# Two bias rows stored once per partition, and 13 filler matmuls instead of 16 ahead of the transpositions, on a tile of ones from VectorE

## The edit

The host now stores bv and bo as 128 equal rows (128 x 512 f32), and each is loaded as such; before, one row of 512 in HBM was read 128 times by a broadcast access pattern. The bytes that land in SBUF are the same. VectorE writes the tile of ones as its first instruction, in place of GpSimd, and the fillers multiply this tile instead of the identity; TensorE waits for it at its start, and for the identity only ahead of the first transposition. The fillers are 12 and 1 instead of 13 and 3.

```diff
-FIRST_FILL = (13, 3)
+FIRST_FILL = (12, 1)
...
+        absum_ready = sem("absum_ready")
...
-            sp.dma_start(bv_sb[:], bv.partition_broadcast(P)).then_inc(bv_loaded, 16)
+            sp.dma_start(bv_sb[:], bv).then_inc(bv_loaded, 16)
...
-            sp.dma_start(bo_sb[:], bo.partition_broadcast(P)).then_inc(bo_loaded, 16)
+            sp.dma_start(bo_sb[:], bo).then_inc(bo_loaded, 16)
...
-                pool.memset(absum[:], 0.0).then_inc(ones_ready, 1)
-                pool.memset(ones[:], 1.0).then_inc(ones_ready, 1)
+                pool.memset(absum[:], 0.0).then_inc(absum_ready, 1)
...
-                    a.wait_ge(ones_ready, 1)
+                    a.wait_ge(absum_ready, 1)
...
+            dve.memset(ones[:], 1.0).then_inc(ones_ready, 1)
             for kind, *x in DVE_PLAN:
                 work[kind](*x)
...
                 for _ in range(FIRST_FILL[n]):
-                    mm(ps[:, FILL_BANK, 0:P], ident[:], ident[:], start=True, stop=True)
+                    mm(ps[:, FILL_BANK, 0:P], ones[:], ones[:], start=True, stop=True)
 
             def x_transposed(n):
+                if n == 0:
+                    pe.wait_ge(ident_ready, 2)
                 pe.wait_ge(xn_ready, n + 1)
...
-                pe.wait_ge(ones_ready, 2)
                 open_place(("wsum", m))
...
-            pe.wait_ge(ident_ready, 2)
+            pe.wait_ge(ones_ready, 1)
             for kind, *x in PE_PLAN:
                 work[kind](*x)
...
+    rows = lambda b: np.ascontiguousarray(np.broadcast_to(np.asarray(b), (P, D)))
...
-        "wv": lay(t(L0_attn_Wv), HALVES), "bv": np.asarray(L0_attn_bv), "wo": t(L0_attn_Wo),
-        "bo": np.asarray(L0_attn_bo), "wg": t(L0_ffn_w_gate), "wu": t(L0_ffn_w_up), "wd": t(L0_ffn_w_down),
+        "wv": lay(t(L0_attn_Wv), HALVES), "bv": rows(L0_attn_bv), "wo": t(L0_attn_Wo),
+        "bo": rows(L0_attn_bo), "wg": t(L0_ffn_w_gate), "wu": t(L0_ffn_w_up), "wd": t(L0_ffn_w_down),
```

## The computation

```python
# x (4, 512, 512), 32 heads of 16, FFN width 1376, all f32
def attn(x, Wq, bq, Wk, bk, Wv, bv, Wo, bo):
    q, k, v = (heads(x @ W.T + b) for W, b in ((Wq, bq), (Wk, bk), (Wv, bv)))
    scores = where(causal, einsum('bhqd,bhkd->bhqk', q, k) / sqrt(16), -inf)
    return merge(einsum('bhqk,bhkd->bhqd', softmax(scores), v)) @ Wo.T + bo

def bitlinear(x, w):
    scale = mean(abs(w))
    return x @ (round(clip(w / (scale + 1e-5), -1, 1)) * scale).T

def ffn(h, w_gate, w_up, w_down):
    return bitlinear(bitlinear(h, w_gate) * bitlinear(h, w_up), w_down)

x = x + attn(layernorm(x), ...)
x = x + ffn(layernorm(x), ...)
```

## Where the time went without the edit

| what | before |
|---|---|
| time, median | 131.34 us |
| time, lowest | 131.12 us |
| the profiled execution: its own time | 130.98 us |
| its span, slowest core | 128.8 us |
| spans of cores 0 to 7 | 128.8, 127.8, 128.7, 128.5, 128.8, 127.8, 127.8, 127.7 us |
| granted TensorE clock, each core | 0.999 to 1.000 |
| PE busy (matmul) | 121.0 us, 94% |
| DVE busy | 80.5 us, 62% |
| ACT busy | 77.8 us, 60% |
| POOL busy | 55.7 us, 43% |
| bv_sb load, 256 KB | 7.4 us from issue to landing |
| bo_sb load, 256 KB | 23.3 us from issue to landing |

### Profiler output for the unedited kernel

The page is one execution under the profiler, slowest core; times in us unless marked ns, Lnnn a source line. Parts: engine busy times, 40 slices in busy tenths (PEclk is TensorE's granted clock), DMA queues, the critical chain, the costliest instruction groups (busy, mean ns, idle before and its releaser), DMA issues.

```text
span 128.8 us, 3966 instructions; the slowest of 8 cores (127.7 to 128.8 us)
## 1 busy us (share of the span) xinstructions
PE 121.0 (94%) x1592; PEld 97.5 (76%) x1592; DVE 80.5 (62%) x265; ACT 77.8 (60%) x130; POOL 55.7 (43%) x107
## 2 busy tenths in 40 slices
PE   4989999999999999999699999999999999999991
PEld 4978879868688866767676975678896398999770
DVE  0720799455769999969772997999921474222022
ACT  4031242799499968889786897782696124663200
POOL 7410120070059437594109948791174560732320
PEclk9999999999999999999999999999999999999999
DMA  3898999999999899700000000000000000000004
GB/s 92 180 291 274 354 245 283 294 315 333 315 379 194 144 267 372 269 4 5 0 5 8 3 0 5 0 5 0 5 0 5 0 5 0 0 5 0 0 5 163
DMA packets 6321, 15.53 MB, mean 121 GB/s; under 512 B 704, under 2 KB 960, under 8 KB 6304
## 3 DMA queue, kind: packets, MB, share of 16 engines
q1 hardware_dynamic: 6304, 15.28, 40.0%
HBM read 14.76 MB, written 0.52 MB: 119 GB/s over the span
## 4 chain that ended last, share of the span: by engine, by line
PE 64%; DMA 11%; DVE 10%; SPq 6%; ACT 4%; issue 2%; DVEq 0%
PE ps L889 13%; DMA wg_sb<-in_wg 11%; PE ps L800 9%; PE ps L815 8%; PE ps L788 7%; PE ps L903 7%; PE ps L833 7%; PE ps L868 6%; PE ps L850 4%; DVE ps L610 3%; SPq L360 3%; PE ps L778 3%; ACT probs L515 2%; SPq L352 2%; DVE den L639 1%
## 5 line engine op out<-in xcount | busy, mean ns | idle before, releaser
L610 DVE CUSTOM_DVE_ANT_0 ps<-ps,future 128x256 f32<-128x256 f32 (+1 forms) x64 | 33.6, 592 | 8.4 <-PE ps L815 8.0
L515 ACT ACTIVATE probs<-ps 128x896 f32<-128x896 f32 (+1 forms) x24 | 20.0, 882 | 4.1 <-PE ps L833 4.1
L800 PE MATMUL ps<-wv_sb,xT 128*128 128x256 f32 x64 | 17.8, 388 | 0.1
L788 PE MATMUL ps<-xT,wk_sb 128*128 128x256 f32 x64 | 17.8, 386 | 0.0
L833 PEld LDWEIGHTS ps<-q_sb,k_sb 32*128 32x128 f32 x384 | 12.1, 186 | 4.8 <-ACT probs L515 2.1
L833 PE MATMUL ps<-q_sb,k_sb 32*128 32x128 f32 (+1 forms) x384 | 13.4, 275 | 1.8 <-ACT probs L515 1.4
L478 POOL TENSOR_TENSOR il<-inter,ih 128x256 f16<-128x256 f32 (+1 forms) x12 | 7.5, 631 | 16.5 <-ACT ih L560 16.4
L815 PE MATMUL ps<-k_sb,q_sb 32*128 32x256 f32 (+1 forms) x128 | 13.7, 518 | 0.8 <-ACT k_sb L503 0.4
L503 ACT ACTIVATE k_sb<-ps,columns 128x256 f32<-128x256 f32 x16 | 8.1, 559 | 8.9 <-PE ps L788 8.8
L800 PEld LDWEIGHTS ps<-wv_sb,xT 128*128 128x128 f32 x64 | 11.0, 190 | 2.6 <-issue 1.3
L555 ACT ACTIVATE gate_s<-ps 128x256 f32<-128x256 f32 (+1 forms) x12 | 4.4, 364 | 14.1 <-PE ps L889 14.1
(11 more groups left out here) (84 smaller groups left out, 259.1 us busy)
## 6 DMA issues: line engine op xcount, KB each, us to landing
wg_sb<-in_wg SPq DMA_DIRECT2D x4, 688.0 KB, 16.2
wu_sb<-in_wu SPq DMA_DIRECT2D x4, 688.0 KB, 21.6
wd_sb<-in_wd SPq DMA_DIRECT2D x5, 512.0 KB, 16.8
xa<-in_xk SPq DMA_DIRECT2D x4, 256.0 KB, 6.2
wk_sb<-in_wk SPq DMA_DIRECT2D x4, 256.0 KB, 9.1
wq_sb<-in_wq SPq DMA_DIRECT2D x4, 256.0 KB, 9.3
wv_sb<-in_wv SPq DMA_DIRECT2D x2, 512.0 KB, 8.3
wo_sb<-in_wo SPq DMA_DIRECT2D x1, 1024.0 KB, 22.2
```

Of the source, the lines that this page charges most:

```text
L515: act.activation(probs[qt][t % PROBS[qt]][:, 2 * n:2 * n + 2, 0:cols], pair, ACT.Exp, scale=HD ** -0.5).then_inc(exp_done[qt], 1)
L610: dve.tensor_tensor_reduce(out=part, in0=part, in1=future[:, lo:L], scale=1.0, scalar=NEG, op0=ALU.add, op1=ALU.max, accum_out=mx[blk % 2] ...
L788: i = mm(place(("k", half, n), 0, LQ), wk_sb[:, n, P * c:P * c + P], xT[:, c, LQ * half:LQ * half + LQ], start=(c == 0), stop=(c == NC - 1))
L800: i = mm(place(("v", late, n), 0, HF), xT[:, c, P * at:P * at + P], wv_sb[:, half, c, :], start=(c == 0), stop=(c == NC - 1))
```

## Measured

Faster: a run takes 0.56% less time than it did.

The changed kernel takes 130.32 us (median) where the kernel before takes 131.32 us in the same sessions: a ratio of 0.9944, with a 95% interval of 0.9916 to 0.9971. A ratio here is not the quotient of the two medians (0.9924 for these), which lies inside the interval. The forecast was 130.6 us.

What follows compares the result with a forecast made beforehand. TensorE, 94% busy in a fixed order, was taken to end about 119 us after its first query product, which the fillers held back on core 4. Slowest span 128.8 less 0.6 gave 130.6 us, between 129.5 and 131.6.

Steps and rivals of the forecast that it cites:

- what bounded the slowest cores: Start of core 4: fillers, not data, hold back the first transposition and the queries; 0.7 us off that core.
- the price of the broadcast: Load of bv: its broadcast was not visibly slow, so core 0 gains at most half of its 0.9 us Wk wait.
- The sum of the start: Before the first query product: fillers start near 1.0 us, transpositions at about 6.7 and 7.7, queries near 9.0.
- The sum itself: Slowest span: 128.8 less 0.6 us, given as about 130.6 us of time.
- The forecast's way to a slower kernel: Gaps ahead of both transpositions delay TensorE's full rate; 3.3 us of products run at half speed, 134 us; slower by over 2% 0.04.

## Looking back

### Why the time came out as forecast, and why the cause did not

**The main cause.** The kernel went from 131.32 to 130.32 us (ratio 0.9944), and the main cause is the layout of bv in HBM. With both biases laid out and the old fillers kept, the kernel took 130.41 us against 131.04 for the kernel before on the same chip, a ratio of 0.9942 (0.9915 to 0.9968). With the new fillers and the old broadcast loads it took 131.66 us, 1.0023 (0.9985 to 1.0062): no gain. With bo broadcast again and the rest of the change kept it took 130.25 us, 0.9924 (0.9895 to 0.9952), so bo has no part in it that shows.

**How it works.** bv is an early load, and behind it in the queue stand the second Wk block and, further on, the first block of w_gate. TensorE needs the one near 12 us and waits, through ScalarE's fixed order (the magnitudes of w_gate ahead of a copy of keys), for the other near 23 us. With bv read 128 times from one row, a core moved 275 GB/s from 3 to 22 us in the mean; with bv laid out, 296 to 299. Core 0 ran its products on the second Wk block at 13.40 us before, after a wait of 0.90 us for it, and at 11.88 after. Core 4 got w_gate's block at 23.41 us before and at 22.03 after. Those two cores were the slowest, at 128.8 us, and ended at 127.4 and 127.6 us. Their queries had also moved up, by 0.45 and 0.96 us, and that could count only because the loads came earlier too.

**The step that failed: what bounded the slowest cores.** The forecast took 0.7 us off core 4 because its fillers ran until 7.48 us, past the moment (6.58) at which the first tile was ready. The two rows were read rightly, and the transposition did come earlier, but the end of that core hung on a load: its unit of scores waited 0.43 us, up to 26.08 us, for a copy of keys that ScalarE could make only after w_gate's block. The page of the profile said so: the chain of that core held a load of w_gate with 11% of the span and the fillers nowhere. With the loads as they were, a start that is 0.6 us earlier only makes the wait longer: the kernel with the new fillers alone started its queries 0.4 and 0.6 us earlier in the mean of the cores (8.97 and 8.76 us on two chips, against 9.38 before), waited up to 0.96 us for that copy on the full-clock chip, and was no faster. Lost clock is not the reason: its 89 cores at the full clock ended at 128.48 us in the mean, against 128.44 (267 cores) for the kernel before on that chip.

**The second step that failed: the price of the broadcast.** It was judged by bv's own landing on core 0, 7.4 us after its issue, as quick as its neighbours, and the layout was booked with half of 0.9 us on one core at most. bv lands hardly sooner when laid out: 7.0 us in the mean of the cores against 7.2. The price is paid by what stands behind it. No row of bv could show that; the stretches of the load rate do. The dip just ahead of the landing of w_gate's block comes at 18 to 20 us (180 GB/s before, 323 with the biases laid out), some 7 us after bv has landed, with 342 and 333 GB/s from 11 to 17 us. How bv's layout leads to a dip so late is open. It is not the number of packets, 6321 in both, nor a later issue of w_gate's block (9.8 us in both). Nor is it bo's broadcast, issued only at 19 to 21 us: with bo alone broadcast the rate from 18 to 20 us was 323 GB/s. By the Trainium skill, page "DMA: Bandwidth & Descriptors", section "Rules for kernel authors", a load's outermost dimension should hold a multiple of 16, ideally the 128 partitions, so that all engines share it, and a leading broadcast of few copies breaks that. Both forms here have 128 outermost, so the rule lets both use all engines, and the difference of the traces is not the one that it warns of.

**What was right.** The sum of the start: fillers from 1.11 us (1.0 forecast), first transposition at 6.47 (6.7), second at 7.47 (7.7), queries at 8.80 (9.0). On the five cores that waited for no load behind their first queries before (1, 3, 5, 6 and 7), the end followed the start: queries 0.46 us and end 0.50 us earlier in the mean. With the loads in time the fillers add something to the mean core. On one chip the cores at the full clock ended at 128.44 us (267 cores) in the kernel before, at 128.48 (89) with the new fillers alone, at 127.95 (94) with the biases laid out alone, and at 127.64 (88) with bv laid out and the new fillers. So the fillers are worth 0.3 us to a core once bv is laid out, with a standard error of 0.03 to 0.07 us on each of the four means over executions, and nothing while bv is broadcast. In the time of the slowest core, 130.25 against 130.41 us, the intervals of the two ratios overlap, so there a gain is likely and small, and not shown. That a later start costs its full length was seen with 24 first fillers, on a chip at 0.83 of the clock: 1.68 us later, 1.75 us longer than with 13 and 3.

**Why the number held all the same.** By luck. The forecast took 0.6 us off the slowest span and put it down to the fillers, which alone gave nothing; the layout of the biases, booked with next to nothing, gave 0.63 us alone (131.04 to 130.41 us). The whole change took off 1.1 us (128.8 to 127.7) in the profiled execution and 1.0 us in the median, and the range was wide enough for the difference. The sum itself has two slips: 131.34 less 0.6 is 130.7 and not 130.6, and with 0.45 us at most for core 0, that core would still have ended at some 128.4 us, which allows 0.4 and not 0.6.

**The forecast's way to a slower kernel** (a gap behind the fillers puts off the full rate) exists: with 8 first fillers instead of 12 the kernel took 132.36 us, 1.0081 (1.0048 to 1.0113) of the kernel before. On four of its cores the pace stayed at the low rate up to the first key products (2.75 to 2.85 us for eight passes instead of 1.89); on the other four it had risen, and the granted clock then fell to 0.50, on one core for nearly seven microseconds. The changed kernel may stand near that edge. Its fillers leave up to 1.13 us idle (core 6), and in 4 of its 20 executions a single core had a mean clock of 0.984 to 0.985 and ended at 129.6 to 129.9 us, which made the time 131.3 to 131.6 us instead of about 130.2. Over all executions with 12 and 1 fillers a core had a mean clock of 0.973 to 0.987 in 11 of 366 cases (cores at 0.83 left out), over those with 13 and 3 in 2 of 430. They are spread unevenly: 5 of 94 with the biases broadcast, none of 88 with only bo broadcast. No such core of the changed kernel was profiled; that it is the same fall to 0.50 is argued from the equal mean clock (0.984) of a core of the 8-filler kernel whose fall was seen. The Trainium skill, page "TensorE: Matmul & The Clock Gate", section "What's actually happening", has two levels of the clock and a moment of the rise that differs from run to run; the traces agree: in one execution of the kernel before, the 26 passes of the first fillers took 4.98 us on core 7, where the rate rose at about 5.4 us, and 5.92 us on core 3, where it had not risen by their end at 7.55 us.

### What to carry to other kernels

- Ask the slowest core's chain first. A delay on the path at 7 us is worth nothing if a load ends a wait of the same engine at 23 us; look for the last wait that the stretch leads to, in the order of each engine.
- Judge a load also by what stands behind it in the queue: compare the rate of a stretch, and not only the time from issue to landing. A broadcast from HBM ahead of loads that something waits for is worth laying out once, for 254 KB of HBM more.
- Fillers that keep the clock up have a number under which they cost more than they free: 8 are too few here, and 12 may be near it. Count the executions in which a single core shows a lower clock, and read the pace of the first products, since the clock column stayed at 1.00 while they ran at the low rate.

### What the runs showed of the hardware that was not expected

- A 256 KB load of one 2 KB row repeated 128 times lands as quickly as one of 128 rows (7.2 and 7.0 us), but the core's loads together run at 250 to 267 against 302 to 315 GB/s from 9 to 11 us, and at 174 to 180 against 310 to 323 GB/s from 18 to 20 us, long after it has landed. From 11 to 17 us the rates are alike (342 to 354 against 333 to 336).
- bo's broadcast, issued at 19 to 21 us, did no harm that the time shows (130.25 us), though it is the same pattern as bv's.
- Laying out the biases is worth 0.6% at the full clock (0.9942) and nothing that shows at 0.83 of it (1.0007, 0.9987 to 1.0026). The whole change was not run at 0.83.
- 1.95 us of idle TensorE behind 3.5 us of fillers was followed, about 1.0 us after work had begun again (6.53 us), by a fall to the 1.2 GHz level that lasted until past 14 us.
- The clock column reads 1.00 while the first passes run at half pace: 0.21 us a filler pass against 0.11 later, and 1.08 us for a transposition against 0.63.
